# Tile order, bias order and column-wise parts at the two ends of a fused attention block

## The edit

- At the head, the first tile of columns is loaded ahead of the token weights. TensorE runs eleven filler products for nine, then the mean, then the bias product, then the projection of tile 0, then the token product of chunk 0. The energies of chunks 0 and 1 are put between the two halves of the projections of tiles 1 and 2, and the token product of chunk 2 between two turns. VectorE takes the logits of chunk 1 ahead of a projection's evacuation.
- At the end, the ups of the first two feature tiles, the GELUs of the first two and the last two, and all the downs are done for columns 0 to 127 ("first") and 128 to 263 ("last") by themselves, the downs into two banks.
- The 8 text rows are worked out turned: features on the partitions, 2 x 8 columns, with the bias as a column; they are stored as 128 pieces of 64 B, and the host turns them back.

Left out of the diff are the packed weights with the bias column, the shapes of the tiles and a memset that is no longer needed.

```diff
@@ -224,10 +226,15 @@
 
         KVT_BANK, DEN_BANK, NUM_BANK = [4, 5], 6, [4, 5]
         R_BANK, X2_BANK, P_BANK, ROOT_BANK = [1, 2, 0], [3, 6, 7], 4, 5
-        F_BANK, U_BANK, Y2_BANK = [1, 2, 0, 3, 6, 7, 4], 5, [2, 0, 3]
+        UPS = [(0, "first"), (1, "first"), (0, "last"), (1, "last"), (2, "all"), (3, "all"), (4, "all"), (5, "all"), (6, "all"), (7, "all")]
+        GELUS = [(0, "first"), (1, "first"), (0, "last"), (1, "last"), (2, "all"), (3, "all"), (4, "all"), (5, "all"),
+                 (6, "first"), (7, "first"), (6, "last"), (7, "last")]
+        F_BANK = {(0, "first"): 2, (1, "first"): 3, (0, "last"): 6, (1, "last"): 4, 2: 0, 3: 1, 4: 2, 5: 3, 6: 6, 7: 4}
+        U_BANK, Y2_BANK = {"first": 5, "last": 7}, [2, 0, 3]
         U1_BANK = 2
 
         FIRST_COLS, LAST_COLS = slice(0, P), slice(P, N2)
+        FF_COLS = {"first": FIRST_COLS, "last": LAST_COLS, "all": slice(0, N2)}
         p_first, p_last = ps[:, P_BANK, FIRST_COLS], ps[:, R_BANK[2], LAST_COLS]
         root_first, root_last = ps[:, ROOT_BANK, FIRST_COLS], ps[:, R_BANK[0], LAST_COLS]
@@ -301,6 +308,9 @@
         def slot(g):
             return RING if g == TXT_TILE else g % RING
 
+        def up_bank(i, part):
+            return F_BANK[i if part == "all" else (i, part)]
+
         def xT_chunk(c):
             return xT[:, KD * CHUNK * c:KD * CHUNK * (c + 1)]
@@ -330,8 +340,8 @@
                 sp.dma_start(xh[:, chunk_cols(c), :], xrow[:, chunk_cols(c), :]).then_inc(x_in[c], 16)
 
             sp.dma_start(kvw[:], kv_w).then_inc(kv_in, 16)
+            load_cols(0)
             sp.dma_start(tokw[:], tok_w).then_inc(tok_in, 16)
-            load_cols(0)
             load_rows(0)
             load_cols(1)
             load_rows(1)
@@ -346,9 +356,11 @@
             sp.dma_start(restw[:], rest_w).then_inc(rest_in, 16)
 
 
-            for t in range(TILES2):
+            for t in range(TILES2 - 1):
                 sp.wait_ge(fin_ready[t], 1)
-                sp.dma_start(out[t * P:t * P + ROWS2[t], :], res[0:ROWS2[t], t, :]).then_inc(out_stored, 16)
+                sp.dma_start(out[t * P:(t + 1) * P, :], res[:, t, :]).then_inc(out_stored, 16)
+            sp.wait_ge(fin_ready[TILES2 - 1], 1)
+            sp.dma_start(out[OWN_IMG:N2, :].rearrange("t (a n) -> (t a) n", n=KD * OWN_TXT), res_txt[:].rearrange("p k t -> p (k t)")).then_inc(out_stored, 16)
             sp.wait_ge(out_stored, 16 * TILES2)
 
         @block.gpsimd
@@ -443,9 +454,12 @@
                 cols = group_cols(tiles)
                 pool.wait_ge(var2_ready, i + 1)
                 nc.gpsimd.tensor_tensor(rs2[:, cols], ve2[:, cols], mhalf[:, cols], ALU.pow).then_inc(rstd2_ready, 1)
-            for t in range(TILES2):
+            for t in range(TILES2 - 1):
                 pool.wait_ge(y_copied[t], 1)
                 nc.gpsimd.tensor_tensor(yb[:, t, :], y2[:, t, :], b2r, ALU.add).then_inc(yb_ready, 1)
+            pool.wait_ge(y2T_ready, TILES2)
+            by_token = b2_col.rearrange("p (k t) -> p k t", t=1).to_broadcast([P, KD, OWN_TXT])
+            nc.gpsimd.tensor_tensor(yb_txt[:], y2T[:, :, OWN_IMG:N2], by_token, ALU.add).then_inc(yb_ready, 1)
 
         @block.scalar
         def _(act):
@@ -587,10 +601,15 @@
             copy_p(FIRST_COLS, p_first, 1)
             copy_p(LAST_COLS, p_last, 2)
             act.wait_ge(rest_in, 16)
-            for i in range(FT):
-                act.wait_ge(ff_done, i + 1)
-                nc.scalar.activation(act_ff[:, i, :], ps[:, F_BANK[i % len(F_BANK)], 0:N2], ACT.Gelu_apprx_tanh,
+            def gelu(i, part):
+                up_of = (i, part) if (i, part) in UPS else (i, "all")
+                act.wait_ge(ff_done, UPS.index(up_of) + 1)
+                cols = FF_COLS[part]
+                nc.scalar.activation(act_ff[:, i, cols], ps[:, up_bank(*up_of), cols], ACT.Gelu_apprx_tanh,
                                      bias=b1f[:, FORDER[i]:FORDER[i] + 1]).then_inc(gelu_ready, 1)
+
+            for i, part_of in GELUS:
+                gelu(i, part_of)
 
         @block.vector
         def _(dve):
@@ -722,8 +741,8 @@
             image_statistics(1)
             scaled(0)
             project(("kv", 0))
+            logits(1)
             project(("kv", 1))
-            logits(1)
             weights(1)
             scales(1)
             scaled(1)
@@ -840,16 +859,18 @@
             scale_p(FIRST_COLS, root_first, 1)
             scale_p(LAST_COLS, root_last, 2)
 
-            dve.wait_ge(u_done, 1)
-            dve.wait_ge(pool_set, 2)
-            nc.vector.tensor_copy(uT[:, 0:P], ps[:, U_BANK, 0:P]).then_inc(u_ready, 1)
-            nc.vector.tensor_copy(uT[:, P:N2], ps[:, U_BANK, P:N2]).then_inc(u_ready, 1)
-
-            for t in range(TILES2):
-                r = ROWS2[t]
+            for i, part_of in enumerate(("first", "last")):
+                cols = FF_COLS[part_of]
+                dve.wait_ge(u_done, i + 1)
+                nc.vector.tensor_copy(uT[:, cols], ps[:, U_BANK[part_of], cols]).then_inc(u_ready, 1)
+
+            for t in range(TILES2 - 1):
                 dve.wait_ge(yb_ready, t + 1)
                 dve.wait_ge(y_done, t + 1)
-                nc.vector.tensor_tensor(res[0:r, t, :], ps[0:r, Y2_BANK[t], 0:D], yb[0:r, t, :], ALU.add).then_inc(fin_ready[t], 1)
+                nc.vector.tensor_tensor(res[:, t, :], ps[:, Y2_BANK[t], 0:D], yb[:, t, :], ALU.add).then_inc(fin_ready[t], 1)
+            dve.wait_ge(yb_ready, TILES2)
+            dve.wait_ge(y_done, TILES2)
+            nc.vector.tensor_tensor(res_txt[:], halves(ps[:, Y2_BANK[TILES2 - 1], 0:KD * OWN_TXT]), yb_txt[:], ALU.add).then_inc(fin_ready[TILES2 - 1], 1)
 
         @block.tensor
         def _(pe):
@@ -905,7 +926,7 @@
                 else:
                     pe.wait_ge(proj_ready, READY_OF[before])
 
-            def project(g):
+            def project(g, between=None):
                 e, c = ("kv", g), CHUNK_OF[g]
                 bank_free(e)
                 if c >= SPLIT_FROM:
@@ -913,7 +934,10 @@
                     pe.wait_ge(x_lo_ready, c - SPLIT_FROM + 1)
                     project_parts(ps[:, rotation_bank(e), 0:2 * D], g, wkv_parts)
                     return
+                pe.wait_ge(xT_in[c], 16)
                 for k in range(KD):
+                    if k == 1 and between is not None:
+                        energies(between)
                     pe.wait_ge(centred, k + 1)
                     ins = nc.tensor.matmul(ps[:, rotation_bank(e), 0:2 * D], halves(xT_chunk(c))[:, k, tile_cols(g)], wkv[:, k, :],
                                            start=k == 0, stop=k == KD - 1)
@@ -1072,21 +1096,19 @@
                     ins.then_inc(ksum_done, 1)
 
             pe.wait_ge(ones_set, 1)
-            keep_busy(9 * P)
+            keep_busy(11 * P)
             pe.wait_ge(warm_set, 1)
+            mean_of(wkv_sum, wkv_added, ps[:, MEAN_BANK, 0:2 * D]).then_inc(mean_done, 1)
             spread_bias()
-            mean_of(wkv_sum, wkv_added, ps[:, MEAN_BANK, 0:2 * D]).then_inc(mean_done, 1)
+            project(0)
             hidden(0)
-            project(0)
-            energies(0)
-            project(1)
+            project(1, between=0)
             hidden(1)
-            project(2)
-            energies(1)
+            project(2, between=1)
             pe.wait_ge(idn_in, 16)
             turn(0)
+            hidden(2)
             turn(1)
-            hidden(2)
             project(3)
             score(0)
             turn(2)
@@ -1222,28 +1244,48 @@
             spread_root(1)
             spread_root(2).then_inc(root_done, 1)
 
-            def up(i):
-                f, rows = FORDER[i], slice(RANK * (i % 2), RANK * (i % 2 + 1))
-                nc.tensor.matmul(ps[:, F_BANK[i % len(F_BANK)], 0:N2], v1[rows, f * P:(f + 1) * P], pr[rows, :], start=True, stop=True).then_inc(ff_done, 1)
-
-            def down(i):
-                side = i % 2
-                ins = nc.tensor.matmul(ps[RANK * side:RANK * (side + 1), U_BANK, 0:N2], u2[:, FORDER[i], :], act_ff[:, i, :],
-                                       start=i < 2, stop=i >= FT - 2, tile_position=(0, RANK * side))
-                if i == FT - 1:
-                    ins.then_inc(u_done, 1)
-
+            def up(i, part):
+                f, rows, cols = FORDER[i], slice(RANK * (i % 2), RANK * (i % 2 + 1)), FF_COLS[part]
+                nc.tensor.matmul(ps[:, up_bank(i, part), cols], v1[rows, f * P:(f + 1) * P], pr[rows, cols], start=True, stop=True).then_inc(ff_done, 1)
+
+            def down(i, part):
+                side, cols = i % 2, FF_COLS[part]
+                pe.wait_ge(gelu_ready, GELUS.index((i, part) if (i, part) in GELUS else (i, "all")) + 1)
+                return nc.tensor.matmul(ps[RANK * side:RANK * (side + 1), U_BANK[part], cols], u2[:, FORDER[i], :], act_ff[:, i, cols],
+                                        start=i < 2, stop=i >= FT - 2, tile_position=(0, RANK * side))
+
+            pe.wait_ge(pr_ready, 1)
```

(55 more changed lines are left out.)

## What the kernel has to compute

```python
def _L0_tok_ref(encoder_outputs, W1, b1, W2, b2):
    h = jnp.tanh(encoder_outputs @ W1 + b1)
    energy = h @ W2 + b2
    energy = jnp.transpose(energy, (0, 3, 2, 1))
    weights = jax.nn.softmax(jnp.squeeze(energy, -1), axis=1)
    out = (encoder_outputs * weights[..., None]).sum(axis=1)
    return out
...
def _apply_kernel(x, orf):
    proj = jnp.einsum('bhld,md->bhlm', x, orf) / d_k ** 0.25
    norm = jnp.sum(x * x, axis=-1, keepdims=True) / (2.0 * math.sqrt(d_k))
    return (jnp.exp(proj - norm) + EPS) / math.sqrt(m)
q, k, v = split(x @ Wq.T + bq), split(x @ Wk.T + bk), split(x @ Wv.T + bv)
q_phi, k_phi = _apply_kernel(q, orf), _apply_kernel(k, orf)
kv = jnp.einsum('bhlm,bhld->bhmd', k_phi, v)
num = jnp.einsum('bhlm,bhmd->bhld', q_phi, kv)
den = jnp.einsum('bhlm,bhm->bhl', q_phi, jnp.sum(k_phi, axis=2))
out = num / den[..., None]
...
def _L0_ffn_ref(x, U1, V1, b1, U2, V2, b2):
    P = jnp.einsum('bsd,dr->bsr', x, U1)
    H = jax.nn.gelu(jnp.einsum('bsr,rf->bsf', P, V1) + b1)
    Q = jnp.einsum('bsf,fr->bsr', H, U2)
    return jnp.einsum('bsr,rd->bsd', Q, V2) + b2

h = _L0_tok_ref(x, W1, b1, W2, b2)                       # 2 batches, 1024 image rows, 256 wide
h = jnp.concatenate([h, _L0_txt_ref(x_txt, w)], axis=1)  # 32 text rows, gathered
h = h + _L0_attn_ref(_layernorm(h), ...)                 # 16 heads of 16, 64 features
h = h + _L0_ffn_ref(_layernorm(h), U1, V1, b1, U2, V2, b2)  # rank 64, 1024 wide
```

## Baseline

| what | us |
|---|---|
| time, median of 3 runs (lowest to highest) | 75.41 (74.15 to 75.41) |
| time of the profiled execution | 74.03 |
| its span, slowest core (range of the 8 cores) | 72.0 (70.3 to 72.0) |
| TensorE busy (PE) | 64.9 (90%) |
| VectorE busy (DVE) | 38.1 (53%) |
| ScalarE busy (ACT) | 30.2 (42%) |
| GpSimd busy (POOL) | 30.3 (42%) |
| TensorE busy from 0 to 6, 6 to 8 and 8 to 20 us | 5.02, 0.94, 11.89 |
| TensorE busy from 20 to 55, 55 to 64 and 64 to 72 us | 34.18, 8.19, 4.72 |
| chain that ended last, share of the span | PE 76%, DMA 9%, DVE 4%, ACT 3% |

### Its profile

The page is one execution under the profiler, slowest core; times in us unless marked ns, Lnnn a source line. Parts: engine busy times, 40 slices in busy tenths (PEclk is TensorE's granted clock), DMA queues, the critical chain, the costliest instruction groups (busy, mean ns, idle before and its releaser), DMA issues.

```text
span 72.0 us, 1842 instructions; the slowest of 8 cores (70.3 to 72.0 us)
## 1 busy us (share of the span) xinstructions
PE 64.9 (90%) x746; PEld 45.6 (63%) x746; DVE 38.1 (53%) x116; ACT 30.2 (42%) x57; POOL 30.3 (42%) x44
## 2 busy tenths in 40 slices
PE   4998499999999999998999999999989899799740
PEld 4992446667578887774879767774554588675410
DVE  2030654997599779872993234520178868300260
ACT  0433072204754836068317175445524506279000
POOL 7100140300820051099999999999800004940000
PEclk9999999999999999999999999999999999999999
DMA  0986998999963000000000000000000000000022
GB/s 9 302 153 69 335 256 169 369 425 407 276 182 55 0 0 0 9 0 0 0 9 0 0 0 9 0 5 0 9 0 0 0 0 0 9 0 0 0 78 72
DMA packets 2810, 5.77 MB, mean 80 GB/s; under 512 B 457, under 2 KB 1233, under 8 KB 2674
## 3 DMA queue, kind: packets, MB, share of 16 engines
q1 hardware_dynamic: 2464, 5.45, 25.3%
q0 software_dynamic: 48, 0.13, 1.3%
q10 hardware_dynamic: 290, 0.07, 0.4%
HBM read 5.38 MB, written 0.27 MB: 79 GB/s over the span
## 4 chain that ended last, share of the span: by engine, by line
PE 76%; DMA 9%; DVE 4%; ACT 3%; issue 3%; SPq 1%; DVEq 0%
PE ps L925 11%; PE ps L918 10%; DMA xT<-in_xcol 9%; PE ps L1012 7%; PE ps L878 5%; PE ps L1017 5%; PE ps L1051 5%; PE ps L1185 4%; PE ps L1231 4%; ACT kphi L503 3%; PE ps L1227 3%; PE ps L1155 2%; PE ps L968 2%; PE ps L1038 2%; DVE res L852 2%
## 5 line engine op out<-in xcount | busy, mean ns | idle before, releaser
L503 ACT ACTIVATE kphi<-ps 128x1024 f32<-128x1024 f32 x8 | 8.2, 1030 | 11.3 <-PE ps L1017 11.3
L371 POOL TENSOR_TENSOR rs<-vw,mhalf 128x2 f32<-128x2 f32 (+1 forms) x5 | 3.8, 751 | 16.4 <-DVE vw L663 16.4
L401 POOL TENSOR_TENSOR ksum<-ksum,kphi 128x1024 f32<-128x1024 f32 x4 | 9.0, 2253 | 0.6
L918 PE MATMUL ps<-wkv,xT 128*128 128x512 f32 x16 | 7.6, 598 | 0.0
L678 DVE SCALAR_TENSOR_TENSOR kvt<-ps,sc,bkv 128x512 f32<-128x512 f32 x8 | 5.8, 746 | 2.3 <-PE ps L925 2.2
L925 PE MATMUL ps<-wkv_parts,x_parts 128*128 128x512 f32 x24 | 6.7, 413 | 0.0
L1012 PE MATMUL ps<-orf,ks 32*128 32x128 f32 x128 | 5.8, 296 | 0.1
L1012 PEld LDWEIGHTS ps<-orf,ks 32*128 32x128 f32 x128 | 4.3, 185 | 2.3 <-issue 1.5
L878 PE MATMUL ps<-xT,tokw 128*128 128x256 f32 x16 | 4.3, 390 | 1.2 <-DMA xT<-in_xcol 1.2
L1017 PE MATMUL ps<-orfw,ksq 32*128 32x128 f32 x128 | 5.1, 273 | 0.0
L859 PE MATMUL ps<-ones 128*128 128x128 f32 x18 | 4.2, 430 | 1.0 <-POOL ones L356 1.0
(11 more groups left out here) (145 smaller groups left out, 123.5 us busy)
## 6 DMA issues: line engine op xcount, KB each, us to landing
restw<-in_rest_w SPq DMA_DIRECT2D x1, 1348.0 KB, 10.9
xT<-in_xcol SPq DMA_DIRECT2D x4, 256.0 KB, 7.9
xh<-in_xrow SPq DMA_DIRECT2D x4, 256.0 KB, 8.2
kvw<-in_kv_w SPq DMA_DIRECT2D x1, 512.0 KB, 3.6
qryw<-in_qry_w SPq DMA_DIRECT2D x1, 384.0 KB, 9.1
outw<-in_out_w SPq DMA_DIRECT2D x1, 384.0 KB, 7.9
out<-res SPq DMA_DIRECT2D x2, 128.0 KB
tokw<-in_tok_w SPq DMA_DIRECT2D x1, 129.5 KB, 3.5
```

Of the source, the lines that this page charges most:

```text
L371: nc.gpsimd.tensor_tensor(rs[:, cols], vw[:, 1, cols], mhalf[:, cols], ALU.pow).then_inc(rstd_ready, 1)
L401: nc.gpsimd.tensor_tensor(ksum[0:r], a, kphi[0:r, slot(g), :, :, 0:P], ALU.add).then_inc(ksum_ready, 2 if before == 1 else 1)
L503: nc.scalar.activation(by_pair, ps[0:r, S_BANK:S_BANK + PPH, 0:KD * P].rearrange("p j (k m) -> p j k m", k=KD), ACT.Exp).then_inc(phi_read ...
L918: ins = nc.tensor.matmul(ps[:, rotation_bank(e), 0:2 * D], halves(xT_chunk(c))[:, k, tile_cols(g)], wkv[:, k, :], start=k == 0, stop=k == ...
```

## Timing with the edit

The kernel now needs 0.54% less time.

The changed kernel takes 73.88 us (median of 20 runs, 73.57 to 76.46) against 74.41 us for the kernel before in 20 runs beside it (73.86 to 80.95). The ratio is 0.9946, 95% interval [0.9924, 0.9968]: 0.5% faster, some 0.4 to 0.5 us. Forecast were 72.8 us and a gain of 1.2 us.

The account below looks back on a forecast made before the run. TensorE was taken to bound nearly the whole span, 64.9 of 72.0 us busy. From 74.03 us, 0.2 at the head and 1.0 at the end were subtracted, giving 72.8 us, range 71.9 to 74.2.

Parts of the forecast that it names:

- 1.0 at the end: Serial end of the kernel: earlier GELU, shorter last downs and nearly vanishing text work together gain 1.0 us.
- 0.2 at the head: Head: first projection about 0.5 us before 8.11, at best 1.1, against 0.15 us of tanh idle twice; net gain 0.2 us.
- GELU starting about 0.5 us sooner: End: first ups start some 0.35 us earlier and are half as long, so GELU begins about 0.5 us sooner.
- 3.78 us for its twelve parts: End: GELU work grows from 3.08 us for eight whole to 3.78 for four whole and eight halves, ending near 66.4.
- shorter last downs: End: the last downs have 136 columns instead of 264, saving 0.2 us.
- a text product and an add that nearly vanish: End: text rows need sixteen columns for 256, so one product and one of three final adds (1.28 us together) nearly vanish.
- a half GELU: End: a half should take 0.28 us, by copies of 128 and 256 columns (277 and 384 ns); a whole takes 0.385.
- 128 short pieces: Text store at the end: its 128 short pieces may give a little back; no size was given.
- the first projection can start once the tile and the centred weights are there: Head: with tile loaded first and mean before bias, the first projection starts about 0.5 us before 8.11, at best 1.1.
- the price of the tanh: Head: a 0.47 us tanh has only a 0.43 us half projection to hide behind; 0.15 us idle at each of two places.
- 1.18 us of idle ahead of the token product: Head: TensorE idles 1.18 us until the first column tile lands; loading that tile before the token weights should recover some.
- The strongest way to the other side: Two added fillers push first projection to about 9.0, tanh waits add 0.3, longer GELU eats the end's gain: 75.2 us.

## Review

### Why the prediction was right in one part and wrong in the other

**The main cause.** The forecast gain of 1.2 us was 1.0 at the end and 0.2 at the head. The end's changes shorten the path to the last add by the 1.0 us, of which 0.34 are lost again behind it, so 0.66 reach the end of the span. The head's changes did not gain 0.2 us but cost 0.3 by the ratio: alone they gave 1.004 [1.0006, 1.0075] to the kernel before, though equal medians (74.51 and 74.52 us). That leaves the 0.4 us that were measured, 0.9946 [0.9924, 0.9968]. The head's cost comes from the new orders of TensorE and VectorE. With both put back and all else kept, the output projection started at 56.33 us in the median of the cores instead of 56.95, the median core's span over all runs was 70.9 us instead of 71.4, and the ratio to the kernel before was 0.9886 [0.983, 0.9941], though the median time fell by only 0.1 us. The two orders were put back as a whole; that the first projection ahead of the token product is the part that costs is read from the traces.

**The end: right up to the last add.** The forecast was GELU starting about 0.5 us sooner, 3.78 us for its twelve parts, shorter last downs, a text product and an add that nearly vanish, and 1.0 us in sum. Measured: 0.65 us sooner, 3.69 us, and from the output projection to the last add 12.89 to 12.92 us became 11.90 to 11.93 us on the eight cores. Pricing a half GELU from two copies of 128 and 256 columns worked.

**The stores: seen, but left out of the sum.** The forecast said that 128 short pieces "may give a little back", and put that at nothing in the sum. From the last add to the end of the span it is 2.40 us for 2.06, so 0.34 us were given back. With eight pieces of 1 KB in their place it was 2.26 us, so the pieces account for about 0.14. The larger part is SyncE: it issues the three stores one behind the other, and now that the last add follows the one before so closely, the last issue starts 0.34 us after its add and ends 0.79 us after it, where it ended 0.50 us after it before.

**The head: wrong in sign.** The step that failed is that "the first projection can start once the tile and the centred weights are there", about 0.5 us before 8.11. The weights were taken as there in time. They are not: in the changed kernel 1.97 us or more lie between the start of the mean product and the first projection on every core (the product, VectorE's subtraction of 0.65 us for the first half, and the handing over), where the token product, which needs no centred weights, could follow the mean's start after 0.86 us. Before the change the token product covered the centring, which so cost TensorE nothing. Before, on core 0:

```profile
5.90 1.02 PE L867 MATMUL ps<-wkv_sum,avg 128*128 128x512 f32 x2
...
6.76 1.03 PE L878 MATMUL ps<-xT,tokw 128*128 128x256 f32 x4
```

With the old loads and the bias product ahead of the mean, the new order left TensorE idle for 0.95 us until the centring was done. The changed kernel fills that gap with the bias product, which in the old order had run while TensorE waited for the weights anyway.

The second missed step is the price of the tanh, put at 0.15 us of idle in each of two places, since its 0.47 us had "only a 0.43 us half projection" to hide behind. No idle is listed for TensorE at either place on any core. The 1.72 us are those of one whole projection: its count of four is two products of two rows each, so half of it is 0.86 us and covers the tanh. In the changed kernel, core 4:

```profile
10.97 1.02 PE L942 MATMUL ps<-wkv,xT 128*128 128x512 f32 x2
11.24 0.47 ACT L480 ACTIVATE hT<-ps,tokw 128x256 f32<-128x256 f32 x1 [2.38 <-PE ps L899]
...
11.83 0.54 PE L907 MATMUL ps<-tokw,hT 128*128 128x1 f32 x4
```

What waits is the first turn: token product, tanh, energies, logits, softmax weights, scale and evacuation are one chain through four engines, it begins 2.0 us later (10.11 for 8.11 on the slowest core of each kernel), and the first turn now stands at its end. From first product to first score it is 11.38 us instead of 11.09 in the median of the cores.

The third is the reading of one core. The 1.18 us of idle ahead of the token product are those of the profiled core, the slowest of its execution. Five of its eight cores started the token product 0.86 to 0.96 us after the mean, with no wait for the tile. There was no idle to win in the median core, so the new load order could gain it nothing: with the old orders the output projection starts at 56.33 us with it and at 56.36 without.

**The strongest way to the other side** was that two more fillers hold back the mean by 0.9 us. On six of the changed kernel's eight cores the mean starts 0.14 to 0.15 us after VectorE's sum of the weight halves and so waits for the weights, not for the fillers. With nine fillers for eleven it was so on all eight; the first product came 0.27 us sooner in the median of the cores, but the sum itself had started 0.38 us sooner there. And with nine the kernel's median time was 74.94 us: 12 of its 48 core spans were 72.5 us or more, against 2 of 160, and the two late cores that were traced had lost 1.7 us in the mean and bias products.

**What the forecast had no term for** is the spread of the cores. The time is that of the slowest, 72.4 us before against a median core of 71.4. The changed kernel's median core is no faster (71.4), its slowest is (71.8). All kernels with the new orders and eleven fillers have 0.4 us between the two, those with the old orders 0.85 to 1.0. With the old order a core whose first tile lands late loses all of the wait (2.08 us on one core), while the new order makes every core wait for its weights' chain, behind which a late tile disappears; this reading of the spread is argued from the traces and was not tested by itself. Whatever its cause, the closer spread is where the head's 0.6 us of the median core went: of them the time shows 0.3 by the ratio and none by the medians.

### What to carry to other kernels

Before moving a product forward, follow both its inputs to their producers: one that needs only loaded data is the cover for one that needs a computed operand, and swapping them puts the chain in the open. Other work put into the new gap hides it from the idle column without making it free. Read an idle stretch on every core before counting it, and a kernel's spans by median and by slowest core: what shortens the path and what removes late cores are two effects, and the time shows their sum. Count a product by the rows that the trace gives it before halving its price. When an order is put back in a test, the orders of the other engines that were tuned to it go back with it.

### What the runs showed of the hardware

TensorE can run at half speed while the profile's granted clock reads 1.00. Behind 0.64 us of idle after 4.21 us of fillers, float32 products of 512 columns took 1.84 and 1.71 us, where those of other cores took 0.86 to 0.93, and the window's row reads 1.00. Neither the number of fillers nor the idle stretch settles it. With eleven fillers, one core whose weights came late idled 0.57 us and then had 1.84 and 1.70 us too. With nine, another idled 0.59 us and had 0.96. In the kernel before, one core had no idle of note behind its fillers, and its first wide product still took 1.79 us. The durations are those of the 1.2 GHz level, the clock column says the 2.4 GHz one. The Trainium skill, "TensorE: Matmul & The Clock Gate", section "Wait — 56ns, not 53.3ns?", gives 426.7 ns for 512 columns on a cold array and 215.7 ns on a warm one; the products here take four times either, 1.71 and 0.86 us, so the step between the two levels is the same in this trace. Its section "Seeing it yourself" warns that the trace's clock events are not to be trusted fully; the 1.00 beside 1.84 us agrees with that.

A float32 product of 512 columns has two rows in these profiles, 0.86 us together at full speed, so a count of x4 is two products.

SyncE issues stores one behind the other, 0.35 to 0.52 us each: a store whose add ended 0.1 us behind the one before was issued 0.34 us after that add.

A ScalarE GELU of 128 or 136 columns costs more than half of one of 264: eight halves and four whole took 3.69 us where eight whole take 3.08.
